# Eight batches of normalized attention and a mixing layer on one core: the first inverse norms loaded in six parts, and several steps of the first, the middle and the last batches reordered

### What does this kernel compute?

```python
# x: (8, 512, 128); H = 8 key heads, QH = 16 query heads (2 per key head), DH = 64
def attn(x):
    x = rmsnorm(x, norm_w)
    q, k, v = heads(x @ Wq), heads(x @ Wkv[:, :512]), heads(x @ Wkv[:, 512:])
    q = q / norm(q) * (q_gamma + 1) * sqrt(DH)        # norm over DH
    k = k / norm(k) * (k_gamma + 1) * sqrt(DH)
    sim = tanh(q @ k.T / 50) * 50 * DH ** -0.5         # per head
    a = softmax(causal(sim))
    return (a @ v) @ Wout
def ffn(x):
    return real(ifft(fft(x) @ w)) + bias               # a 128 x 128 real matrix
x = x + layernorm(attn(layernorm(x)))
x = x + layernorm(ffn(layernorm(x)))
```

### Which lines change?

- Start: the inverse norms of the very first pair are loaded by six transfers (for keys, first queries and second queries, two halves each) with one semaphore for each of the three parts, in place of two transfers of three parts each; DVE waits for each part by itself. The normalization of the second pair stands before the first batch's iteration and no longer in it. PE projects for batch 1 first and sums the squares of pairs 2 and 3 behind it, with the bank order to match; on DVE `setup_mix` stands ahead of the inverse norms.
- Middle: in the fourth step of a batch, `x1_stats` stands behind `weigh` and no longer ahead of it.
- End: the denominators of the last pair are made from `sums` (32 matmul records, where `last_denominators` has 80), `last_project` of the first chunk stands ahead of `mixing`, and the rest of it, two chunks and one, where all of it stood; `second_residual` of batch 6 stands between the two groups of the last `weigh`, where it stood behind the output's statistics.

```diff
--- before.py
+++ after.py
@@ -48,11 +48,11 @@
     uses = [("xT", 0)]
     for i in range(PAIRS):
         uses += [("pj", 0, i, k) for k in range(3)] + [("first_ssq",)] * (i == 1) + [("ssq", 0, 0)] * (i == 2)
-    uses += [("v", 0, t) for t in range(T)] + [("xT", 1), ("ssq", 0, 1)]
+    uses += [("v", 0, t) for t in range(T)] + [("xT", 1)]
     for b in range(B):
         nb, prep = b + 1, b <= B - 2
         for i in range(PAIRS):
-            uses += [("pj", nb, i, k) for k in range(3)] * prep
+            uses += [("pj", nb, i, k) for k in range(3)] * prep + [("ssq", 0, 1)] * (b == 0 and i == 0)
             if i == 0:
                 uses += [("x1T", b - 2)] * (b >= 2) + [("bias",)] * (b == 1) + [("den", b - 1, PAIRS - 1)] * (b >= 1)
             elif i == 1:
@@ -63,7 +63,7 @@
             else:
                 uses += [("v", nb, 2), ("v", nb, 3)] * prep + [("xT", b + 2)] * (b <= B - 3)
                 uses += [("den", b, 2)] + [("ssq", nb, 1)] * prep
-    return uses + [("x1T", B - 2), ("den", B - 1, PAIRS - 1), ("mix", B - 2)] + [("last_x1T", half) for half in range(2)]
+    return uses + [("x1T", B - 2), ("mix", B - 2), ("den", B - 1, PAIRS - 1)] + [("last_x1T", half) for half in range(2)]
 
 
 BANK_AT = {use: n for n, use in enumerate(bank_sequence())}
@@ -168,7 +168,7 @@
         mv_done = [sem(f"mv{k}_done") for k in range(4)]
         ve_done = [sem(f"ve{k}_done") for k in range(4)]
         rs_done = [sem(f"rs{k}_done") for k in range(4)]
-        rn_stored = sem("rn_stored"); scale_done = [sem(f"scale{i}_done") for i in range(2)]
+        rn_stored = sem("rn_stored"); scale_done = [sem(f"scale{i}_done") for i in range(2)]; first_scale = [sem(f"first_scale{k}") for k in range(3)]
         sq_done = sem("sq_done"); first_sq = [sem("first_sq_even"), sem("first_sq_odd")]; rn_chain = sem("rn_chain"); norm_done = sem("norm_done")
         s_done = sem("s_done"); tanh_done = sem("tanh_done"); exp_done = sem("exp_done")
         mask_done = sem("mask_done"); sum_done = sem("sum_done"); av_done = sem("av_done")
@@ -259,6 +259,15 @@
                         src = den_of[h:h + 1, g, 0:N].broadcast_to([DH, N])
                         sp.dma_start(spread[h * DH:(h + 1) * DH, g, :], src).then_inc(spread_done[g], 16)
 
+            def spread_first_norms():
+
+
+                sp.wait_ge(rn_stored, 16)
+                for k in range(3):
+                    for h in range(2):
+                        sp.dma_start(scale[0][h * DH:(h + 1) * DH, k, :],
+                                     rn_of[h:h + 1, k * N:(k + 1) * N].broadcast_to([DH, N])).then_inc(first_scale[k], 16)
+
             def store_first_norms():
                 wait(sp, rn_chain, RN_STEPS)
                 sp.dma_start(rn_rows.rearrange("r t n -> t r n"), rn[:]).then_inc(rn_stored, 16)
@@ -268,7 +277,10 @@
 
                 chain = 2 * m + group + 1
                 wait(sp, rn_chain, RN_STEPS * (chain + 1))
-                wait(sp, scale_done[0], 32 * max(chain - 1, 1))
+                if chain == 1:
+                    for k in range(3):
+                        sp.wait_ge(first_scale[k], 32)
+                wait(sp, scale_done[0], 32 * max(chain - 2, 0))
                 wait(sp, scale_done[1], 32 * (chain - 1))
                 sp.dma_start(rn_rows.rearrange("r t n -> t r n"), rn[:]).then_inc(rn_stored, 16)
 
@@ -324,7 +336,7 @@
 
             load_tokens(2, 0)
             store_first_norms()
-            spread_norms(0, 0)
+            spread_first_norms()
             store_norms(0, 0)
             spread_norms(0, 1)
             batches(iteration)
@@ -526,6 +538,7 @@
 
             def last_project(chunks):
                 wait(pe, o_done, PAIRS * (B - 1) + max(chunks) + 1)
+                wait(pe, tanh_done, UNITS * UN * B)
                 for half in range(2):
                     for t in (2 * half, 2 * half + 1):
                         for c in chunks:
@@ -551,12 +564,12 @@
 
 
                 p, nb = b - 1, b + 1
+                if prep:
+                    project(nb, i)
                 if b == 0 and i == 0:
                     for k in range(2):
                         pe.wait_ge(first_sq[k], 2)
                     sum_squares(("ssq", 0, 1), (0, 1))
-                if prep:
-                    project(nb, i)
                 if i == 0:
                     if late:
                         x1_transpose(b - 2)
@@ -634,13 +647,14 @@
             token_transpose(1)
             batches(iteration)
             x1_transpose(B - 2)
-            last_denominators(B - 1, PAIRS - 1)
+            last_project((0,))
             mixing(B - 2)
+            denominators(B - 1, PAIRS - 1)
             values(B - 1, UN - 2)
             for g in range(G):
                 last_fan(g)
             values(B - 1, UN - 1)
-            last_project((0, 1, 2))
+            last_project((1, 2))
             last_project((3,))
             for half in range(2):
                 last_mixing(half)
@@ -998,9 +1012,14 @@
 
                 n = PAIRS * m + i
                 kq, by = raw[n % RAW_BUFS], scale[i % 2]
-                wait(ve, scale_done[i % 2], 32 * (n // 2 + 1))
+                if n == 0:
+                    ve.wait_ge(first_scale[0], 32)
+                else:
+                    wait(ve, scale_done[i % 2], 32 * (n // 2 + i % 2))
                 ve.tensor_tensor(kq[:, 0, :], kq[:, 0, :], by[:, 0, :], ALU.mult).then_inc(norm_done, 1)
                 for g in range(G):
+                    if n == 0:
+                        ve.wait_ge(first_scale[1 + g], 32)
                     ve.scalar_tensor_tensor(out=kq[:, 1 + g, :], in0=kq[:, 1 + g, :],
                                             scalar=gain[:, g * PAIRS + i:g * PAIRS + i + 1], in1=by[:, 1 + g, :],
                                             op0=ALU.mult, op1=ALU.mult).then_inc(norm_done, 1)
@@ -1040,11 +1059,10 @@
             def weigh(b, i):
 
                 n = PAIRS * b + i
-                last = n == PAIRS * B - 1
                 wait(ve, o_done, n)
                 for g in range(G):
                     wait(ve, av_done, G * n + g + 1)
-                    wait(ve, *((last_spread, g + 1) if last else (spread_done[g], 32 * (n + 1))))
+                    wait(ve, spread_done[g], 32 * (n + 1))
                     ve.tensor_tensor(og[g][:], acc[:, g, :], spread[:, g, :], ALU.mult).then_inc(og_done, 1)
                 wait(ve, og_done, G * (n + 1))
                 if i == 0 and b >= 1:
@@ -1084,6 +1102,20 @@
                 for t in range(T):
                     ve.scalar_tensor_tensor(out=res[:, t, :], in0=y[:, t, :], scalar=ln[3][3][:, t:t + 1],
                                             in1=x1[p % 2][:, t, :], op0=ALU.mult, op1=ALU.add).then_inc(res_done, 1)
+
+            def last_weigh():
+
+
+                n = PAIRS * B - 1
+                wait(ve, o_done, n)
+                for g in range(G):
+                    if g == 1:
+                        second_residual(B - 2)
+                    wait(ve, av_done, G * n + g + 1)
+                    wait(ve, last_spread, g + 1)
+                    ve.tensor_tensor(og[g][:], acc[:, g, :], spread[:, g, :], ALU.mult).then_inc(og_done, 1)
+                wait(ve, og_done, G * (n + 1))
+                ve.tensor_tensor(oT[:, PAIRS - 1, :], og[0][:], og[1][:], ALU.add).then_inc(o_done, 1)
 
             def stats_half(k, half, tile):
                 st, mv = ln[k][0], ln[k][1]
@@ -1116,9 +1148,9 @@
                 p, nb = b - 1, b + 1
                 for i in range(PAIRS):
                     if i == 0:
-                        inverse_norms(2 * b + 2, "ssq", b, 1)
                         if b == 0:
                             setup_mix()
+                        inverse_norms(2 * b + 2, "ssq", b, 1)
                     elif i == 1:
                         if ahead:
                             token_stats(b + 2)
@@ -1127,10 +1159,11 @@
                             inverse_norms(2 * nb + 1, "ssq", nb, 0)
                     elif post and prep:
                         first_residual(p)
-                        x1_stats(p)
                     if prep:
                         if i >= 2:
                             weigh(b, i - 2)
+                            if i == 3 and post:
+                                x1_stats(p)
                         elif post:
                             weigh(p, i + 2)
                     if i >= 1:
@@ -1150,7 +1183,8 @@
                             first_residual(p)
                             x1_stats(p)
                     if i < 3:
-                        normalize(b, i + 1)
+                        if b >= 1 or i >= 1:
+                            normalize(b, i + 1)
                     elif prep:
                         normalize(nb, 0)
                     if prep:
@@ -1158,7 +1192,7 @@
                             invert(b, i - 1)
                         elif post:
                             invert(p, PAIRS - 1)
```

(7 more changed lines are left out.)

### What does the profiler show before the change?

One profiled execution on the slowest core, in us unless ns is written; L12 is line 12 of the kernel. 1 busy time (PEld: TensorE's weight loads), 2 busy tenths in 40 slices (PEclk: granted clock), 3 DMA queues, 4 the chain that ended last, 5 costly groups with the idle time before them and its releaser, 6 DMA issues.

```text
span 564.3 us, 12193 instructions
## 1 busy us (share of the span) xinstructions
PE 537.3 (95%) x4633; PEld 298.0 (53%) x4633; DVE 426.7 (76%) x1008; ACT 435.9 (77%) x451; POOL 192.5 (34%) x377
## 2 busy tenths in 40 slices
PE   6888999999999999999999999999999999999993
PEld 4343545456454645555454564556455564656462
DVE  4765767886886778859887779877888597779956
ACT  3679888887889788888888878887888878887820
POOL 2004422361412524243423524135242224335523
PEclk9999999999999999999999999999999999999997
DMA  5234143543426133532445234252345323444221
GB/s 173 62 93 103 49 124 73 123 99 80 99 82 157 44 92 92 140 95 65 105 94 141 75 86 117 79 132 54 84 100 119 98 55 102 108 121 100 67 58 38
DMA packets 36472, 53.30 MB, mean 94 GB/s; under 512 B 4277, under 2 KB 23998, under 8 KB 36414
## 3 DMA queue, kind: packets, MB, share of 16 engines
q1 hardware_dynamic: 36414, 52.52, 36.9%
HBM read 47.26 MB, written 5.24 MB: 93 GB/s over the span
## 4 chain that ended last, share of the span: by engine, by line
PE 59%; DVE 17%; ACT 6%; issue 6%; POOL 2%; DMA 2%; SPq 0%; POOLq 0%; DVEq 0%; ACTq 0%
PE acc L419 24%; PE score L401 15%; PE bank L362 4%; PE bank L467 4%; PE bank L440 4%; ACT prob L707 3%; PE bank L370 2%; ACT prob L713 2%; DVE p_sum L1018 2%; DVE ln L947 2%; DVE xres L1064 2%; DVE og L1048 2%; DVE p_sum L1021 2%; PE bank L378 2%; POOL ln L816 1%
## 5 line engine op out<-in xcount | busy, mean ns | idle before, releaser
L843 POOL TENSOR_SCALAR_AFFINE_SELECT prob<-prob 128x256 f32<-128x256 f32 x256 | 125.3, 523 | 272.7 <-ACT prob L713 272.7
L707 ACT ACTIVATE prob<-score 128x768 f32<-128x768 f32 (+1 forms) x192 | 163.0, 882 | 52.3 <-PE score L401 51.4
L401 PE MATMUL score<-raw 64*128 64x512 f32 (+3 forms) x1024 | 164.6, 450 | 4.2 <-ACT prob L707 2.6
L713 ACT ACTIVATE prob<-prob 128x2560 f32<-128x2560 f32 x64 | 150.0, 2344 | 1.0
L419 PE MATMUL acc<-prob,vs 128*64 128x512 f32 (+3 forms) x1024 | 145.1, 436 | 4.3 <-DVE og L1048 3.7
L419 PEld LDWEIGHTS acc<-prob,vs 128*64 128x64 f32 x1024 | 68.5, 137 | 95.1 <-issue 62.5
L401 PEld LDWEIGHTS score<-raw 64*128 64x128 f32 x1024 | 85.8, 186 | 49.4 <-issue 31.4
L362 PE MATMUL bank<-xT,w_c 128*128 128x512 f32 x192 | 97.0, 626 | 2.8 <-DVE ssg L964 0.9
L1029 DVE RECIPROCAL rden<-bank 128x128 f32<-128x128 f32 x32 | 30.6, 956 | 59.9 <-PE bank L440 59.9
L662 ACT COPY raw<-bank 128x512 f32<-128x512 f32 x96 | 56.0, 586 | 20.5 <-PE bank L362 20.4
L1048 DVE TENSOR_TENSOR og<-acc,spread 128x512 f32<-128x512 f32 x64 | 42.3, 685 | 35.5 <-DMA spread<-den_rows 32.2
(11 more groups left out here) (115 smaller groups left out, 465.4 us busy)
## 6 DMA issues: line engine op xcount, KB each, us to landing
scale<-rn_rows SPq DMA_DIRECT2D x64, 384.0 KB, 5.1
spread<-den_rows SPq DMA_DIRECT2D x124, 128.0 KB, 3.2
xin<-in_L_attn_tokens_dram SPq DMA_DIRECT2D x8, 256.0 KB, 5.5
xres<-in_L_attn_tokens_dram SPq DMA_DIRECT2D x8, 256.0 KB, 5.5
den_rows<-rden SPq DMA_DIRECT2D x31, 64.0 KB, 1.6
out_dram<-res SPq DMA_DIRECT2D x7, 256.0 KB, 5.0
rn_rows<-rn SPq DMA_DIRECT2D x17, 64.0 KB
prob<-in_L_attn_Wkv_dram SPq DMA_DIRECT2D x2, 256.0 KB, 4.3
```

The lines of the kernel that those rows point to most:

```text
L401: mm = pe.matmul(s[:, h, at:at + N - j * P], kq[rows, 0, j * P:(j + 1) * P], kq[rows, 1 + g, j * P:N], start=True, stop=True)
L707: act.activation(prob[q % P_BUFS][:, at:at + 2 * w].rearrange("p (g n) -> p g n", g=2), score[(UNITS * k + u) % 2][:, :, 0:w], ACT.Tanh).t ...
L713: act.activation(prob[q % P_BUFS][:], prob[q % P_BUFS][:], ACT.Exp, scale=SOFTCLAMP * DH ** -0.5)\
L843: gp.affine_select(out=blk, in_=blk, compare_op=ALU.is_ge, fill=0.0, base=0, pattern=[[0, 2], [1, P]], channel_multiplier=-1).then_inc(mas ...
```

### How long did it take before?

| what | value |
|---|---|
| time, median of 3 runs (lowest to highest) | 567.94 (567.27 to 568.53) |
| the profiled execution: its own time, its span | 566.02, 564.3 |
| busy share of the span: PE, ACT, DVE, POOL | 95%, 77%, 76%, 34% |
| granted PE clock, mean of the span | 0.994 |
| `sums`, its three DVE steps (L1018, L1021, L1023), mean of one | 942, 708, 456 ns |
| `scale<-rn_rows`, 384 KB each, issue to landing | 5.1 |
| `spread<-den_rows`, 128 KB each, issue to landing | 3.2 |

### What was expected?

PE, busy 95% of the span, was taken to bound the kernel between the first pair and the tail. 567.9 - 2.3 - 2.2 - 0.3 = 563.1, with 0.4 kept for returning waits: 563.5 us, range 561.8 to 565.6.

### Did it help?

The kernel now needs 0.87% less time.

The kernel after took 562.46 us (median of 6 runs, 561.00 to 563.82), the kernel before on the same chip 567.22 us (6 runs). The ratio is 0.9913, with a 95% interval of 0.9892 to 0.9935: about 4.8 us faster.

A forecast was written before the change was run, and what follows sets the result against it.

The forecast's parts named there:

- the middle: Once per batch PE's 0.44 us wait for the weighing goes; five or six batches give about 2.2 us.
- the tail: End of the kernel, through PE's last projection, then DVE and POOL: together about 2.3 us of gain.
- taking the denominators from sums: Tail: 32 records of 80, about 1.4 us less PE, three DVE steps ahead; inverse denominators 0.5 to 1 us earlier.
- a quarter of the output projection moved forward: Tail: a quarter of the last projection's 3.84 us moves into PE's idle time before the masks, worth 0.96 us.
- the residual of batch 6 taken out of the way: Tail: this 1.11 us step leaves the stretch ahead of the last residual, which was held up by about 0.5 us.
- the start: Loading and normalizing the first pairs: 0.3 us of gain, between 1.5 of gain and 1 of loss.
- the balance: Start: normalization about 1.1 us earlier; against it, six issues hold the queue 2.3 us longer and DVE stands still.
- The strongest rival: Start: second pair's norms land 2 to 3 us later, DVE's order slips, middle waits reappear: 568.9 us; chance slower 0.03.

### Why was the prediction right in its number and wrong in its sum?

**The main cause: the layer norm's statistics moved behind the weighing on DVE.** In the fourth step of a middle batch, DVE computed the statistics of the residual for about 1.2 us before it multiplied the attention output by its inverse denominators, and PE's next group of `values` needed that product to be out of its accumulator. With this move alone the kernel took 563.70 us beside 567.54 (ratio 0.9933, 0.9910 to 0.9957), 3.8 us, where the whole change brought 4.8. In the trace of the kernel before PE had 8 waits for that product, 3.7 us in all; with the move alone one of 0.3 us was left, with the whole change none. The stretch from the first scores of the third pair to the last group of `values` (472.55 us before) became 3.4 us shorter with the move alone and 4.05 us shorter with the whole change. The gain is kept to the end because PE has next to no other idle time there. Where the remaining 1 us of the 4.8 comes from is not shown: the start alone and the tail alone moved nothing that can be measured.

**Right in mechanism, too small in size: the middle.** The prediction said that PE's wait of 0.44 us, once per batch, would go, and counted 2.2 us for five or six batches. The term was mis-sized. The view of the waits gave 8 waits and 3.7 us. Six of them stood in the fourth steps of batches 1 to 6, 0.47, four times 0.44 and 0.89 us, 3.1 us together. In batch 6 PE has no tokens of a later batch left to transpose (0.61 us ahead of the scores in a middle batch), so it reached the accumulator earlier and waited longer. The other two, of 0.45 and 0.17 us, stood early in batches 1 and 5, and the statistics were not ahead of them; the 0.3 us that was left with the move alone is the first of these. So the term of 2.2 us was low by 1.2 us against the 3.4 of the move alone, and by 1.85 against the 4.05 of the whole change.

**Wrong: the tail would give 2.3 us.** With the whole tail put back the kernel took 562.63 us, beside 562.46 for the change in full; nothing of it can be measured. The prediction had three terms here, and one failed:

- That taking the denominators from sums, with 32 PE records and not 80, brings the inverse denominators 0.5 to 1 us earlier. It does not. Counted from the start of PE's last full group of `values`, PE spreads the inverse denominators after 11.5 us in the kernel before, after 11.5 us with the denominators from the masked tiles and the rest of the tail as changed, and after 12.2 us with the sums at full clock. The tail (from the start of that group to PE's first transposition of the last batch) takes 20.86 us with the masked tiles, 21.52 us with the sums at full clock, and 23.16 us in the profiled execution of the change, at a low clock. The 80 records took 2.39 us with no wait ahead of them; the sums put three DVE steps behind the last mask, and PE stood still for 1.9 us and then took 1.1 us for the 32 records. The sums added for the group before ran beside two small POOL steps, which took 2.27 us and not 1.20, and so delayed the very mask that the chain waits for. The Trainium skill, page "SBUF — State Buffer", section "SBUF: two separate sides", says that a VectorE instruction with two inputs in SBUF and a GpSimd instruction that reads SBUF take turns at a shared pair of ports, one locked out for the whole instruction of the other. These additions have two such inputs. The first POOL step agrees with it: it takes 0.19 us alone, took 0.81 us here, and ended at 532.41 us, where the addition beside it ended at 532.35. The second does not show it: during its 1.46 us an addition on DVE ran in 0.43 us, as long as elsewhere (spans on POOL are rough). In the times the kernel with the masked tiles took 560.78 us, and its interval overlaps that of the change, so the loss is seen in traces alone. There a low clock behind the first transposition took the gain back.
- That a quarter of the output projection moved forward (0.96 us) and the residual of batch 6 taken out of the way (0.5 us) give 1.46 us. By the traces they did, though the two were not run apart: the tail took 22.30 us before and 20.86 with these two and without the sums, 1.44 less. The records of the last projection took 2.94 us and not 3.84, and PE's wait behind them was 2.13 us and not 2.63.

**Nearly right: the start gives 0.3 us.** Alone it gave nothing that can be measured (566.30 beside 566.40, ratio 0.9997, 0.9977 to 1.0017), and 0.69 us in the pair of traces at full clock. What was said of the balance came true in kind: the first scores start 0.90 us sooner with six parts than with two, the second pair's norms come 0.92 us later, DVE stands still for them for 7.41 us, and PE waits 2.29 us for the mixing setup's copies behind that. The six issues held the queue 3.16 us longer than the two (4.33 beside 1.17 us), not 2.3. The six transfers themselves are worth about 0.25 us.

The forecast was 563.5 us from 567.9, a sum of 4.8 us (2.2 in the middle, 2.3 in the tail, 0.3 in the start) less 0.4 kept back for waits that come back elsewhere; 4.8 us were measured. That they lie so close is luck, for two errors cancelled: 1.2 to 1.85 us too little in the middle, over 2 us too much in the tail. The strongest rival, that late norms of the second pair would let the whole first batch slip, didn't happen: the norms were late, yet in the traces of the kernel before and after the third pair's scores still came 0.39 us sooner. DVE had room for it: ahead of its first inverse denominators it stood idle for 7.1 us in the kernel before, and still for 3.7 us in the kernel after.

What stays open is how often each kernel pays for a low clock behind its wait in the start and in the tail. The traces show it in some executions and not in others, and the times of one kernel differ by 2 to 4 us from run to run, more than the tail's and the start's terms are worth. The times go with the clock: of the runs of the kernel after, the two at a mean granted clock of 0.995 took 561.00 and 562.14 us, the two at 0.989 took 563.71 and 563.82 us.

### What carries over to other kernels?

Price the waits that a reordering removes by the total of their line in the view of waits, less those that don't stand behind the moved work, and not by one instance times a guessed count. Here, where PE is busy 95% of the time, the total came back almost whole: 3.7 us of waits, 3.4 us of gain in the trace with the move alone. Fewer instructions on an engine can be worth nothing in a stretch in which it waits: ask what the replacement puts on the chain between the last event and it, and what it runs beside. On an engine with a fixed order, work that nobody waits for (statistics, a residual of an earlier batch) goes behind the work that frees another engine's buffer.

### What did the runs show of the hardware?

- Behind the same PE wait of 1.9 us the granted clock was 0.56 and then 0.71 of full in one execution (the denominators and 16 `values` records took 1.8 and 3.3 us) and 1.00 in another (1.1 and 2.37 us), in which the kernel had the same tail. In the start a wait of 2.5 us was followed by stretches at 0.50 and 0.52. Of the clock's two levels, 2.4 and 1.2 GHz, 0.50 is the lower one, and a mean between them is a stretch with part of each. The Trainium skill, page "TensorE: Matmul & The Clock Gate", section "What's actually happening", says that the clock goes by how busy PE has recently been, looked at on a beat that doesn't follow the kernel; that the same wait has two outcomes agrees with it.
- Two POOL steps of 128x4 elements took 0.19 and 1.01 us alone, and 0.81 and 1.46 us in a stretch in which DVE added tiles of SBUF.
- SP issued two broadcast transfers of 384 KB in 1.17 us and six of 128 KB in 4.33 us. The median of the six was 0.60 us, close to the 0.58 of each of the two, but one of them took 1.19 us. In the four other traces with six transfers they took 3.88 to 4.36 us, with a longest one of 0.75 to 1.06 us. The queue time went by the number of transfers, not by their size.
